# A graph network of five layers: two of eight quads counted as sums and masked by VectorE, and the later layers' products moved ahead

**Trace summary.** How to read it: one execution, slowest core, us unless ns; L and a number is a source line. 1 busy time by engine, 2 the same in 40 slices (tenths; PEclk the granted TensorE clock), 3 DMA queues, 4 the chain that set the end, 5 groups by cost and what they waited for, 6 DMA issues and landing times.

```text
span 470.3 us, 6397 instructions
## 1 busy us (share of the span) xinstructions
PE 448.9 (95%) x2374; PEld 212.4 (45%) x2390; DVE 182.4 (39%) x694; ACT 226.1 (48%) x383; POOL 113.3 (24%) x155
## 2 busy tenths in 40 slices
PE   6989999999999999999999998999999999999992
PEld 1323333343334433446555554455455555455571
DVE  2220210043005500445544448776726434074454
ACT  3878788879887788335434433434211011100100
POOL 9112612007100300051121204324224232111011
PEclk9999999999999999999999999999999999999997
DMA  8999999999999970010110100000001101000000
GB/s 123 155 154 107 107 107 106 108 107 110 112 110 107 109 81 0 1 22 1 24 22 13 22 13 1 1 0 1 1 1 22 24 12 24 11 24 13 23 13 22
DMA packets 24894, 23.71 MB, mean 50 GB/s; under 512 B 14368, under 2 KB 16288, under 8 KB 24864
## 3 DMA queue, kind: packets, MB, share of 16 engines
q0 software_dynamic: 9360, 16.78, 35.6%
q1 hardware_dynamic: 15216, 6.33, 5.8%
q10 hardware_dynamic: 288, 0.20, 0.2%
HBM read 69.44 MB, written 1.05 MB: 150 GB/s over the span
## 4 chain that ended last, share of the span: by engine, by line
PE 82%; DMA 6%; DVE 5%; POOL 2%; issue 2%; ACT 1%; POOLq 0%; DVEq 0%
PE Y L743 40%; PE both L700 11%; PE both L702 10%; PE Y L670 10%; DMA adjT<-in_adjT 6%; PE both L652 2%; PE both L655 2%; PE both L647 1%; PE both L658 1%; PE both L660 1%; POOL adjT L242 1%; DVE m L430 1%; POOL rstd L214 1%; PE both L723 0%; DVE hrow L454 0%
## 5 line engine op out<-in xcount | busy, mean ns | idle before, releaser
L743 PE MATMUL Y<-adjT,S 128*128 128x512 fp8e4 (+1 forms) x1056 | 228.6, 373 | 1.3 <-POOL S L229 0.9
L312 ACT ACTIVATE wgt<-both 128x512 int16<-128x512 f32 x256 | 152.7, 597 | 31.9 <-PE both L702 15.4
L743 PEld LDWEIGHTS Y<-adjT,S 128*128 128x128 f16 x1056 | 102.7, 99 | 111.0 <-POOL S L229 1.4
L702 PE MATMUL both<-adjT,tri 128*128 128x512 fp8e4 x256 | 98.2, 384 | 0.0
L700 PE MATMUL both<-adjT,fix 128*128 128x512 fp8e4 x248 | 94.7, 382 | 2.9 <-DMA adjT<-in_adjT 2.0
L670 PE MATMUL Y<-wgt,S 128*128 128x512 bf16 x241 | 92.0, 382 | 0.0
L214 POOL TENSOR_TENSOR rstd<-stat,mhalf 128x4 f32<-128x4 f32 (+2 forms) x29 | 31.2, 1075 | 209.2 <-DVE stat L411 209.2
L700 PEld LDWEIGHTS both<-adjT,fix 128*128 128x128 bf16 x248 | 23.9, 96 | 80.2 <-ACT wgt L312 53.0
L293 ACT ACTIVATE yT<-Y 128x512 f32<-128x512 f32 (+1 forms) x17 | 9.7, 572 | 93.0 <-PE Y L743 53.6
L454 DVE TENSOR_TENSOR rz<-both,consts 128x512 f32<-128x512 f32 x4 | 2.8, 692 | 122.5 <-PE both L723 122.5
L242 POOL DMA_DIRECT2D adjT<-in_adjT x63 | 34.1, 595 | 62.7 <-DMA adjT<-in_adjT 62.6
(11 more groups left out here) (98 smaller groups left out, 329.9 us busy)
## 6 DMA issues: line engine op xcount, KB each, us to landing
adjT<-in_adjT POOLq DMA_DIRECT2D x63, 256.0 KB, 39.0
out_rows<-xrow SPq DMA_DIRECT2D x7, 128.0 KB, 1.9
xrow<-in_xrow SPq DMA_DIRECT2D x1, 640.0 KB, 8.3
hrow<-in_w_gates SPq DMA_DIRECT2D x1, 512.0 KB, 13.4
biases<-in_biases SPq DMA_DIRECT2D x1, 416.0 KB, 7.6
x<-S SPq DMA_TRANSPOSE x24, 2.4
xrow<-in_xrow SPq DMA_DIRECT2D x1, 256.0 KB, 4.2
adjT<-in_adjT POOLq DMA_DIRECT2D x2, 128.0 KB, 6.1
```

The lines of the kernel that those rows point to most:

```text
L312: nc.scalar.activation(wgt[:, c, t % 2, :], V[c][:, :], ACT.Relu).then_inc(w_ready[c], 1)
L702: nc.tensor.matmul(V[c][:, :], tri[:, :], adj_tile(q, jb, c), start=False, stop=False, skip_group_check=True).then_inc(v_done[c], 1)
L743: mm = nc.tensor.matmul(Y[g % 2][:, 0:nb * P], S[layer % 2][:, jb, :], cols[:, jb, :], start=(jb == 0), stop=(jb == JB - 1), skip_group_ch ...
```

**Old kernel.**

| | before |
|---|---|
| median of three runs | 471.9 us (471.11 to 472.05) |
| profiled execution: its time, its span | 472.1 us, 470.3 us |
| PE busy | 448.9 us, 95% of the span |
| PE weight loads | 212.4 us |
| ScalarE (ACT) busy | 226.1 us |
| VectorE (DVE) busy | 182.4 us |
| GpSimd (POOL) busy | 113.3 us |
| read from HBM | 69.44 MB |

**Reference program.**

```python
def _L0_gnn_ref(input, adj, weight, bias):
    support = input @ weight
    mask = (adj != 0).astype(support.dtype)
    rank = jnp.cumsum(mask, axis=1)
    deg = rank[:, -1:]
    k = jnp.minimum(deg, float(MAX_NEIGH))
    pos = rank - (deg - k)
    w = mask * jnp.where(pos > 0, DECAY ** (k - pos), 0.0)
    return w @ support + bias

def _ggc(x, adj, W, wih, whh, bih, bhh):       # used twice in L1, relu after each
    m = adj @ (x @ W)
    gi = m @ wih.T + bih
    gh = x @ whh.T + bhh
    i_r, i_z, i_n = jnp.split(gi, 3, axis=-1)
    h_r, h_z, h_n = jnp.split(gh, 3, axis=-1)
    r, z = jax.nn.sigmoid(i_r + h_r), jax.nn.sigmoid(i_z + h_z)
    n = jnp.tanh(i_n + r * h_n)
    return (1.0 - z) * n + z * x

# L2: (D^-1/2 (adj + I) D^-1/2 x) @ W      L3: concat([x, adj @ x / (deg + 1)]) @ W.T
x = _layernorm(x + L0(x, adj));  x = _layernorm(x + L1(x, adj))
x = _layernorm(x + L2(x, adj));  x = _layernorm(x + L3(x, adj))
```

**Change tried.** Two quads of each quarter, 6 and 2, are no longer counted tile by tile. The host orders their rows so that one partition holds four neighbouring sources. VectorE adds the four tiles into one (`sum_quad`, three operations of 1024 columns), PE counts that sum in one step instead of four, ScalarE writes the state of the count to SBUF, and VectorE derives the four tiles' weights from it (`mask_quad`, seven operations of 1024 columns), which PE multiplies some steps later (`MASKED_AT`). A quarter has 26 steps instead of 32. The combine of a quarter's output moves to the fourth step of the next quarter. From the second quarter on, 16 products of layer 1 on rows already finished are put between the last steps of the quarter (`FILL`). Y has four banks instead of two; in layers 1 to 3 the products run up to three groups ahead of the combines, and the takes of Y by ScalarE and VectorE come one group earlier. Layers 3 and 4 are written out in the same manner as layers 1 and 2 below.

```diff
--- before.py
+++ after.py
+MASKED = (6, 2)
+STEPS = []
+for quad in range(G - 1, -1, -1):
+    if quad in MASKED:
+        STEPS.append(("quad", quad))
+    else:
+        STEPS += [("tile", jb) for jb in range(quad * B + B - 1, quad * B - 1, -1)]
+NS = len(STEPS)
+NM = len(MASKED)
...
+        wq = work[:, 0:4 * GC].bitcast(I16).rearrange("p (k c) -> p k c", k=B)
+        seen = [work[:, (4 + i) * GC:(5 + i) * GC].bitcast(I16) for i in range(2)]
+        seen2 = work[:, 6 * GC:7 * GC].bitcast(I16)
+        dsum = [work[:, 14 * GC // 2 + i * GC // 2:14 * GC // 2 + (i + 1) * GC // 2].bitcast(FP8) for i in range(2)]
...
-        Y = [ps(f"Y{c}", [P, GC]) for c in range(2)]
+        Y = [ps(f"Y{c}", [P, GC]) for c in range(4)]
...
+        def bank(layer, g):
+            return Y[(layer * G + g + 2) % 4] if layer else Y[g % 2]
...
-                    if q >= 2 and n == 13:
+                    if q >= 2 and n == 5:
...
+                    if e < G + 2:
+                        act.wait_ge(combined, e - 1)
+                    else:
+                        act.wait_ge(y_out, e - G - 1)
+                    nc.scalar.activation(yT[D:P, e % 2, :], bank(layer, g)[0:D, :], ACT.Copy, scale=1.0 / SCALE).then_inc(y_half, 1)
                 else:
-                    nc.scalar.activation(yT[:, e % 2, 0:nb * P], Y[e % 2][:, 0:nb * P], ACT.Copy).then_inc(y_out, 1)
+                    act.wait_ge(combined, e - 1)
+                    nc.scalar.activation(yT[:, e % 2, 0:nb * P], bank(layer, g)[:, 0:nb * P], ACT.Copy).then_inc(y_out, 1)
+
+            def hi_of_m(layer, g):
+
+                e = layer * G + g
+                act.wait_ge(y_out, e - G + 1)
+                if e >= G + 2:
+                    act.wait_ge(combined, e - 1)
+                nc.scalar.activation(m16[D:P, e % 2, :], m[D:P, e % 2, :], ACT.Copy).then_inc(m_hi, 1)
...
-                for t in range(JB):
+                tiles = 0
+                for s, (kind, at) in enumerate(STEPS):
                     for c in range(2):
-                        act.wait_ge(v_done[c], q * JB + t + 1)
-                        nc.scalar.activation(wgt[:, c, t % 2, :], V[c][:, :], ACT.Relu).then_inc(w_ready[c], 1)
+                        act.wait_ge(v_done[c], q * NS + s + 1)
+                        if kind == "quad":
+                            e = q * NM + MASKED.index(at)
+                            if e >= 2:
+                                act.wait_ge(masked_ready, B * (e - 1))
+                            nc.scalar.activation(seen[e % 2][:, c * GC:(c + 1) * GC], V[c][:, :], ACT.Relu, bias=keep[:, 0:1])\
+                                .then_inc(w_ready[c], 1)
+                        else:
+                            nc.scalar.activation(wgt[:, c, tiles % 2, :], V[c][:, :], ACT.Relu).then_inc(w_ready[c], 1)
+                    tiles += kind == "tile"
...
                 take_y(layer, 0)
-                take_y(layer, 1)
+                if layer in (1, 2):
+                    hi_of_m(layer, 0)
+                else:
+                    take_y(layer, 1)
                 for g in range(units):
                     if layer in (1, 2):
+                        if g < G - 1:
+                            take_y(layer, g + 1)
                         gate(layer, g)
-                    if layer in (1, 2):
+                        if g < G - 1:
+                            hi_of_m(layer, g + 1)
                         new(layer, g)
...
+            def sum_quad(q, quad):
+
+                e = q * NM + MASKED.index(quad)
+                i = q * JP + 2 * (G - 1 - quad)
+                a4 = [adjT[:, q, quad * B + k, :] for k in range(B)]
+                if e >= 1:
+                    dve.wait_ge(dsum_used, e)
+                dve.wait_ge(load[i % NLOAD], 16 * (i // NLOAD + 1))
+                nc.vector.tensor_tensor(dsum[0], a4[3], a4[2], ALU.add, saturate=False).then_inc(dsum_step, 1)
+                i += 1
+                dve.wait_ge(load[i % NLOAD], 16 * (i // NLOAD + 1))
+                nc.vector.tensor_tensor(dsum[1], a4[1], a4[0], ALU.add, saturate=False).then_inc(dsum_step, 1)
+                dve.wait_ge(dsum_step, 2 * e + 2)
+                nc.vector.tensor_tensor(dsum[0], dsum[0], dsum[1], ALU.add, saturate=False).then_inc(dsum_ready, 1)
+
+            def mask_quad(q, quad):
+
+                e = q * NM + MASKED.index(quad)
+                s = STEPS.index(("quad", quad))
+                p0, a4 = seen[e % 2], [adjT[:, q, quad * B + k, :] for k in range(B)]
+
+                def weights(k, seen_now):
+
+                    if e >= 1:
+                        dve.wait_ge(masked_used, B * (e - 1) + B - k)
+                    nc.vector.scalar_tensor_tensor(out=wq[:, k, :], in0=seen_now, scalar=0.0, in1=a4[k], op0=ALU.max, op1=ALU.mult)\
+                        .then_inc(masked_ready, 1)
+
+                def pass_tile(k, seen_now, out):
+
+                    nc.vector.scalar_tensor_tensor(out=out, in0=a4[k], scalar=-float(STEP), in1=seen_now, op0=ALU.mult, op1=ALU.add)\
+                        .then_inc(seen_step, 1)
+
+                for c in range(2):
+                    dve.wait_ge(w_ready[c], q * NS + s + 1)
+                if e >= 1:
+                    dve.wait_ge(masked_ready, B * e)
+                pass_tile(3, p0, seen2)
+                weights(3, p0)
+                dve.wait_ge(seen_step, 3 * e + 1)
+                dve.wait_ge(masked_ready, B * e + 1)
+                pass_tile(2, seen2, p0)
+                weights(2, seen2)
+                dve.wait_ge(seen_step, 3 * e + 2)
+                dve.wait_ge(masked_ready, B * e + 2)
+                pass_tile(1, p0, seen2)
+                weights(1, p0)
+                dve.wait_ge(seen_step, 3 * e + 3)
+                weights(0, seen2)
...
-                if q == Q - 1:
-                    rows0(q - 1)
+                if q >= 1:
+                    sum_quad(q, MASKED[0])
+                    rows0(q - 1, False)
+                    mask_quad(q, MASKED[0])
+                    rows0_out(q - 1)
                     split_rows0(q - 1)
+                for quad in MASKED[1:]:
+                    sum_quad(q, quad)
+                    mask_quad(q, quad)
                 pick_degree(q, 0)
                 pick_degree(q, 1)
...
+                if g == 0:
+                    take_y(layer, 0)
+                    m_lo(e)
+                if g < G - 1:
+                    take_y(layer, g + 1)
...
+                    m_lo(e + 1)
                 dve.wait_ge(n_ready, e - G + 1)
...
+            def weigh_masked(q, quad, k, c):
+
+                e = q * NM + MASKED.index(quad)
+                if c == 0:
+                    pe.wait_ge(masked_ready, B * e + B - k)
+                    if q == 0 and k == B - 1:
+                        pe.wait_ge(s_ready, G - quad)
+                mm = nc.tensor.matmul(Y[c][:, :], S[0][:, quad * B + k, :], wq[:, k, c * GC:(c + 1) * GC].bitcast(BF16),
+                                      start=False, stop=False, skip_group_check=True)
+                if c == 1:
+                    mm.then_inc(masked_used, 1)
+
+            def count(q, c, s, which, stop=False):
+
+                kind, at = STEPS[s]
+                if kind == "tile":
+                    return nc.tensor.matmul(V[c][:, :], (tri, fix)[which][:, :], adj_tile(q, at, c), start=False, stop=stop,
+                                            skip_group_check=True)
+                e = q * NM + MASKED.index(at)
+                if which == 0:
+                    if e == 0:
+                        pe.wait_ge(const_ready, 10)
+                    pe.wait_ge(dsum_ready, e + 1)
+                mm = nc.tensor.matmul(V[c][:, :], (tri_sum, fix_sum)[which][:, :], dsum[0][:, c * GC:(c + 1) * GC],
+                                      start=False, stop=stop, skip_group_check=True)
+                if which == 1 and c == 1:
+                    mm.then_inc(dsum_used, 1)
+                return mm
...
+            FILL = {17: (0, 1), 18: (2, 3, 4), 19: (5, 6), 20: (7,), 21: (8,), 22: (9, 10), 23: (11, 12), 24: (13, 14), 25: (15,)}
+            MASKED_AT = {10: ((6, 3, 0),), 11: ((6, 3, 1),), 12: ((6, 2, 0),), 13: ((6, 2, 1),), 14: ((6, 1, 0), (6, 1, 1)), 15: ((6, 0, 0),), 16: ((6, 0, 1),), 20: ((2, 3, 0),), 21: ((2, 3, 1),), 22: ((2, 2, 0), (2, 2, 1)), 23: ((2, 1, 0),), 24: ((2, 1, 1),), 25: ((2, 0, 0), (2, 0, 1))}
+
+            def slot(q, s):
+
+                if q >= 1 and s == 3:
+                    if q == 1:
+                        pe.wait_ge(const_ready, CONSTS)
+                        pe.wait_ge(gate_const, 4)
+                    combine(0, 2 * q - 2)
+                    combine(0, 2 * q - 1)
+                for quad, k, c in MASKED_AT.get(s, ()):
+                    weigh_masked(q, quad, k, c)
+                for u in FILL.get(s, ()) if q >= 1 else ():
+                    jb = (q - 1) * 2 * B + u // 2
+                    product(1, u % 2, jb, jb + 1)
+
```

(256 more changed lines are left out.)

78 lines of the change are left out of this document (25 added, 53 removed).

**Forecast.** PE's matmuls were taken to set the time almost everywhere. Gains of 6 us (last three quarters), 10.4 (layer 1) and 3 (gate chains) sum to 19.4, less about 1 for late sums: 18.5 us, giving 453.5 us, range 447 to 461.

**Outcome.** Change in run time: -2.8%.

| | before | after |
|---|---|---|
| median | 471.6 us (471.11 to 472.05) | 457.97 us (457.27 to 459.74) |
| ratio, 95% interval | | 0.9717 (0.9687 to 0.9747) |
| span of the profiled execution | 470.3 us | 456.0 us |
| first quarter ends (second `cutw` matmul of the next) | 57.32 us | 63.04 us |
| layer 0 ends (PE's next work is layer 1 alone) | 192.45 us | 192.92 us |

The kernel is 13.6 us faster; 471.6 us is the median of four executions of the kernel before. A `cutw` matmul is the first one that PE writes to a bank V in a quarter; the second of the two marks where a quarter starts. Layer 0 ends when it ended before, but 48 products of layer 1 are done by then.

What follows compares the result with a forecast made beforehand.

Steps and rivals of the forecast that it cites:

- The last three quarters: Layer 0: 24 counting matmuls out (5.2 us), 16 layer 1 products in (3.5 us); 43.0 us each, 6 us less together.
- hand-overs to ScalarE beyond the matmuls: Last three quarters of layer 0: six fewer hand-overs, each costing a little beyond the matmuls, put at 0.4 us per quarter.
- The 10.4 us out of layer 1: Layer 1: it has 48 products fewer, which saves 10.4 us there.
- Layers 1 to 4: After layer 0: products up to three groups ahead cover the gate chains where PE idles; 3 us less.
- The first quarter: Layer 0: gains nearly nothing, because sums wait for all four tiles of a quad and DMA delivers no faster.
- sums that come late: Deduction from the summed gains: about 1 us lost to late sums.
- VectorE's price: Layer 0: 1024 columns take about 1.25 us; twenty such steps make 25 us per quarter, which fits in 43.
- The prediction's way to a slower kernel: Layer 0: mixed fp8 and int16 steps take twice that, PE waits for VectorE, about 510 us; chance of slower 0.05.

**Why the prediction was right about the direction and too high about the gain.**

The kernel went from 471.6 to 457.97 us, 13.6 us faster (ratio 0.9717, 0.9687 to 0.9747). The forecast was 453.5 us, within 447 to 461.

**Main cause.** PE is limited by its number of 512-column matmuls, and the masked quads (two quads of each quarter counted as one sum each, with their weights derived by VectorE) take 24 of them out of each quarter of layer 0. With the masking taken out and all else kept, the kernel took 466.93 us, 9.0 us more. In the last three quarters the masking shortened each by 5.0 to 5.1 us, about the price of 24 matmuls (24 x 0.216 = 5.2 us). The masks also take the hand-overs to ScalarE of six steps out of a quarter. That these are a small part at most shows in 16 added products, which leave ScalarE alone: without masks they made a quarter 3.1 us longer, of 3.5 at PE's rate. The new order of products and combines and the four banks give 3.2 us: with them alone the kernel took 468.42 us. The 48 products of layer 1 done in layer 0 give the small rest, 1.5 us without masks. Put back into layer 1, with masks kept, the time was 460.94 us, 3.0 us more.

**The last three quarters, right in size.** The forecast was 43.0 us each; they took 43.3, 43.5 and 43.0 us, against 45.1, 45.1 and 44.9 before: 5.3 us in all and not 6. Part of the match is luck. The forecast put 0.4 us per quarter on hand-overs to ScalarE beyond the matmuls, and the masks gave no more than the matmuls; but the 16 early products cost 2.8 us and not 3.5.

**The 10.4 us out of layer 1, right.** The time from the end of layer 0 to the end of the kernel fell by 14.8 us, 10.4 of them for the 48 products. Most of it is paid for in layer 0, where the prediction charged 3.5 us per quarter and 2.8 were measured with masks, so that 2.0 us of the 10.4 are gained.

**Layers 1 to 4, a little better than forecast.** 4.4 us in place of 3: between 260 and 300 us of the span PE's idle time fell from 2.9 to 0.4 us. The rest of the 4.4 us was not traced.

**The first quarter, where the prediction failed.** It said that the first quarter "gains nearly nothing". It lost 5.7 us (57.32 to 63.04 us) though it has 24 matmuls fewer. The forecast had set aside about 1 us for sums that come late, so this step is 4.7 us worse than forecast; the last three quarters (0.7 us short) and layers 1 to 4 (1.4 us better) take 0.7 us off that. By these stages it comes to 4.0 us; the time was 4.5 us above the forecast, as the spans differ by 14.3 us and the medians by 13.6. Without masks the first quarter ended at 57.80 us, so the masks cost it 5.2 us, about as much as one later quarter gains. Three things act there:

1. A mask of VectorE ran 5.57 us and not 1.22, because GpSimd's addition of the bias (4.52 us), which began 0.04 us before it, held it up, and PE waited 3.3 us for its weights. With the addition issued two loads later the mask took 1.22 us, PE's wait went away, and the kernel took 454.17 us, 3.8 us less. This is the largest part, and the prediction did not look for it. The Trainium skill (SBUF — State Buffer, section "Who interferes with whom") says that VectorE and GpSimd share a pair of SBUF ports as an exclusive lock, which also holds for a VectorE instruction with two SBUF inputs beside a GpSimd instruction that reads SBUF, and that whichever starts first keeps the pair for the whole instruction while the other blocks fully. The trace agrees that one blocks the other: GpSimd's addition ended at 53.11 us and the mask 1.1 us later, at 54.20, while the addition took 4.52 us, as it did where no mask ran. That the first to start wins did not hold in every run. With the first sum done sooner, and with the early products put back, the mask began 0.23 and 0.29 us before the addition by the profile, whose GpSimd starts are rough, and it was still the mask that waited (5.85 and 5.91 us).
2. A sum needs all four tiles of its quad, as the prediction said, where the old kernel went on with the first that landed. The last load of the second masked quad landed at about 40.3 us, and two additions of 1.22 us stand behind it, so PE could not count this sum before about 42.8 us.
3. The first sum kept PE waiting for 8.0 us. This is the longest wait of the kernel, and shortening it gained nothing: with the sum done 2.6 us sooner PE waited 5.9 us there and 2.1 us at the second sum, and the time was 457.96 us, the same. In that run the end of the quarter was fixed twice, by the load of the second sum and by the blocked mask, which ended at 54.16 us in place of 54.20. Without the collision PE reached the second sum 0.8 us after it was ready (43.43 and 42.63 us), so the first wait costs at most 0.8 us there. Both in the changed kernel and with the sum done sooner, the granted clock fell from 1.00 to 0.50 in the first wait (2.4 to 1.2 GHz), and the first matmuls behind it followed each other in 0.43 us, not 0.216. The Trainium skill (TensorE: Matmul & The Clock Gate, section "Part 1: The HAM clock gate (the "warmup" mystery)") gives these two levels. With the sum done sooner the second wait brought the clock down again, to 0.50 from 44 to 47 us.

With the collision gone the first quarter still ends at 59.69 us, 1.9 us later than without masks. That point 2 and the 0.8 us of point 3 make this rest is argued from the waits, not shown by a run; masks from the second quarter on only were not tried.

**VectorE's price, right.** The forecast was 1.25 us for 1024 columns; the masks took 1.22 us each, in mixed fp8 and int16, and the additions in fp8 1.22 as well. The prediction's way to a slower kernel, steps of twice that time, did not come about: VectorE's busy time rose from 182.4 to 283.2 us.

**The early products, between two readings.** PE's rate alone says that moving 48 products changes nothing; slots left free by loads or by the hand-over to ScalarE would make them free. Measured, they cost 2.8 us per quarter in layer 0 with masks and 3.1 without, in place of 3.5. Moving them back cost 3.0 us, but 1.0 of it is a longer first quarter, which holds none of these products. In its trace the granted clock stood at 0.50 from 55 to 57 us, behind PE's wait for the blocked mask, where it was 1.00 in the changed kernel.

**What to carry to other kernels.**

Where PE is limited by its matmuls, work taken from it and given to an engine with room paid at nearly the full rate of the matmuls, here 5.0 to 5.1 us per quarter for 24 of them. But check the first round by itself: there the loads set the pace and the other engines still do their one-off work, and one such operation of GpSimd took 3.8 us of the gain. Before removing a long wait, look for the next event that it does not move (here a load that landed at 40.3 us and a blocked mask that ended at 54.2 us): PE waits there for what it saved before.

**What the hardware showed unexpectedly.**

- A VectorE operation with two SBUF inputs (int16 and fp8, 1024 columns) that began 0.04 us after GpSimd's 2048-column f32 addition took 5.57 us, and 1.22 us when the two did not overlap. In two other runs it began 0.23 and 0.29 us before the addition by the profile and took 5.85 and 5.91 us.
- PE's wait of 8.0 us brought the granted clock down to 0.50; it was back at 1.00 within 5 us of the first matmul. A later wait of 2.07 us, in the run with the first sum done sooner, was followed by 0.50 too (44 to 47 us), while a wait of 2.69 us in the changed kernel (51.6 to 54.3 us) left it at 1.00.
- VectorE's `scalar_tensor_tensor` on int16 and fp8 and its fp8 addition both take 1.22 us for 1024 columns: the narrow types are about as fast as the line through its f32 operations (416 ns for 256 columns, 693 for 512, so 1.25 us).
